# Loading and context preparation taken into the first attention block of a transformer sequence

**Trace summary.** One profiled execution on the slowest core, in us unless ns is written; L12 is line 12 of the kernel. 1 busy time (PEld: TensorE's weight loads), 2 busy tenths in 40 slices (PEclk: granted clock), 3 DMA queues, 4 the chain that ended last, 5 costly groups with the idle time before them and its releaser, 6 DMA issues. The chain is left out here.

```text
span 1913.4 us, 76406 instructions
## 1 busy us (share of the span) xinstructions
PE 1757.8 (92%) x30739; PEld 1329.4 (69%) x30739; DVE 1246.4 (65%) x3218; ACT 1241.8 (65%) x2209; POOL 867.6 (45%) x1852
## 2 busy tenths in 40 slices
PE   3799999999999986999799997999998997999997
PEld 2477776766666663666577765888886775888886
DVE  5699999988778876554477773666662012666765
ACT  3488888887888883332377764666664443677776
POOL 1688887888888863110122222222222222333333
PEclk8799999999999996999799996999998997999999
DMA  7000000000000000000000000000000000011111
GB/s 218 10 9 9 11 10 9 9 10 12 11 12 12 12 9 1 1 0 0 1 3 3 2 3 8 12 10 13 13 9 5 0 0 7 16 24 28 28 24 33
DMA packets 94080, 29.05 MB, mean 15 GB/s; under 512 B 81328, under 2 KB 89584, under 8 KB 93616
## 3 DMA queue, kind: packets, MB, share of 16 engines
q1 hardware_dynamic: 92160, 20.60, 5.2%
q10 hardware_dynamic: 1584, 3.71, 0.6%
HBM read 10.42 MB, written 4.19 MB: 8 GB/s over the span
## 5 line engine op out<-in xcount | busy, mean ns | idle before, releaser
L1092 POOL TENSOR_TENSOR cross_kbd<-cross_kT,consts 128x308 f32<-128x308 f32 (+1 forms) x192 | 117.6, 615 | 534.1 <-PE cross_T L850 527.7
L845 PE MATMUL cross_T<-cross_qT,cross_kbd 32*103 32x128 f32 (+1 forms) x4096 | 321.7, 285 | 0.5 <-ACT cross_oT L982 0.2
L428 ACT ACTIVATE quant_E<-quant_T,qc 128x1024 f32<-128x1024 f32 (+1 forms) x256 | 243.8, 1003 | 71.4 <-PE quant_T L250 36.9
L838 PE MATMUL cross_S<-cross_kbd,cross_qT 32*128 32x308 f32 (+1 forms) x1536 | 278.9, 439 | 6.4 <-DVE cross_mx L1133 4.9
L416 ACT ACTIVATE quant_p<-quant_T,qc 128x1024 f32<-128x1024 f32 (+1 forms) x256 | 258.1, 1013 | 25.1 <-PE quant_T L250 23.4
L588 DVE TENSOR_REDUCE quant_mx<-quant_S 128x8 f32<-128x1024 f32 (+1 forms) x256 | 256.6, 1002 | 10.1 <-PE quant_S L236 8.9
L845 PEld LDWEIGHTS cross_T<-cross_qT,cross_kbd 32*103 32x103 f32 (+1 forms) x4096 | 237.8, 161 | 2.1 <-ACT cross_mT L976 1.0
L1155 DVE TENSOR_REDUCE cross_mx<-cross_S 128x8 f32<-128x616 f32 (+1 forms) x192 | 132.8, 692 | 137.4 <-PE cross_S L838 137.4
L838 PEld LDWEIGHTS cross_S<-cross_kbd,cross_qT 32*128 32x128 f32 x1536 | 119.7, 189 | 117.8 <-issue 112.2
L1133 DVE TENSOR_REDUCE cross_mx<-cross_S 128x8 f32<-128x616 f32 (+1 forms) x192 | 132.3, 689 | 87.3 <-PE cross_S L838 84.8
L882 PE MATMUL cross_O<-cross_E,cross_vz 103*32 103x128 f32 (+1 forms) x5120 | 183.8, 280 | 2.8 <-DVE cross_o L1169 2.7
(11 more groups left out here) (211 smaller groups left out, 4010.5 us busy)
## 6 DMA issues: line engine op xcount, KB each, us to landing
out<-cross_z SPq DMA_DIRECT2D x15, 256.0 KB, 2.3
cross_vz<-cross_vf SPq DMA_DIRECT2D x64, 38.5 KB
quant_kbd<-quant_kT SPq DMA_DIRECT2D x64, 32.0 KB, 1.9
quant_kbd<-quant_kT SPq DMA_DIRECT2D x64, 19.2 KB, 1.8
mats<-in_mats ACTq DMA_DIRECT2D x1, 1216.0 KB, 8.6
cross_vz<-cross_vf SPq DMA_DIRECT2D x32, 26.0 KB
cross_vz<-cross_vf SPq DMA_DIRECT2D x32, 25.5 KB
L_ff_w<-in_L_ff_w ACTq DMA_DIRECT2D x3, 256.0 KB, 16.2
```

What stands on the lines that cost most here:

```text
L428: nc.scalar.activation(unit(E, t, u).rearrange("p (j x) -> p j x", j=2), ST[u][0:c.RT, :, 0:c.NCH * N], ACT.Exp, scale=c.scale[0:c.RT]).th ...
L838: last = nc.tensor.matmul(S[:, g, 0:COLS], q_of(b, j), k_of(b, j), start=True, stop=True)
L845: nc.tensor.matmul(ST[u][0:RT, g, t * N:(t + 1) * N], k_of(b, j)[:, c0:c0 + RT], q_of(b, j), start=(t == 0), stop=False, skip_group_check= ...
```

**Old kernel.**

- time, median of 3 runs: 1928.9 us (1924.46 to 1933.36)
- the profiled execution: 1915.23 us
- its span: 1913.4 us
- PE busy: 1757.8 us (92%)
- DVE busy: 1246.4 us (65%)
- ACT busy: 1241.8 us (65%)
- POOL busy: 867.6 us (45%)
- mean granted TensorE clock: 0.951

**Reference program.**

```python
def _attn(x, ctx, wq, wk, wv, wo, bo, dq, dk, dv, dw):
    ...
    sim = jnp.einsum('bhid,bhjd->bhij', _fq(q, dq, 128.0, 8), _fq(k, dk, 128.0, 8)) * SCALE
    attn = jax.nn.softmax(sim, axis=-1)
    out = jnp.einsum('bhij,bhjd->bhid', _fq(attn, dw, 0.0, 8), _fq(v, dv, 128.0, 8))
    ...
h1 = _ln(x, ln1_g, ln1_b)
x = _attn(h1, h1, a1_wq, ..., d_w1) + x          # self half
h2 = _ln(x, ln2_g, ln2_b)
x = _attn(h2, context, a2_wq, ..., d_w2) + x     # context half
h3 = _ln(x, ln3_g, ln3_b)
x = a * gelu(g) @ ff_w2 + ff_b2 + x
```

**Patch.**

`load` is gone. Its work is issued inside `quant_attentions`: x is loaded in four quarters and only the statistics of the first 16 sequences stand ahead of the pipeline; those of the other 48 are found in steps -6 to -1. The first four weight matrices are loaded apart from the rest. The context's raw transposes are ten jobs of four tiles in steps 6, 10, ... 42, the normalised ones ten jobs in steps 50, 54, ... 86, all through bank P and with a copy by ScalarE; VectorE finds the context's statistics in steps 2 to 40 and GpSimd alone normalises the tiles in steps 46 to 84. The feed-forward weights share the memory of the context's rows, and are loaded ahead of group 24 by SyncE. The two value buffers share memory too, and are cleared for the context half slot by slot.

```diff
-    CHAINS = ((40, 0, 32), (72, 32, 64))
+    CHAINS = ((None, 0, 16), (0, 16, 64), (40, 0, 32), (72, 32, 64))
+    XC, JOBS = 4, (CT + 3) // 4
...
+        vall = sb("vz", [128, SLOTS, 4 * stages[0].VW], BF16)
+        vz = [vall[:, :, 0:4 * c.VW].rearrange("p s (r x) -> p s r x", r=4) for c in stages]
...
+        def context_job(t):
+            j = (t - 6) // 4 if t < 50 else JOBS + (t - 50) // 4
+            return j if t % 4 == 2 and (0 <= j < JOBS if t < 50 else j < 2 * JOBS) else None
...
+            def wait_p_free(t, context=False):
                 wait_projection_copied(t - 1)
+                if context and (j := context_job(t)) is not None:
+                    pe.wait_ge(*s_chT.at(j + 1))
...
+                if t == T0:
+                    pe.wait_ge(*s_scaled.at(1))
+                if t == -2:
+                    pe.wait_ge(*s_more.at(32))
+                    nc.tensor.matmul(ST[1][:, 1, 0:D], vec('L3_xattn_bv').broadcast_to([128, 128]), mat('L3_Wo'),
+                                     start=True, stop=True).then_inc(*s_l3.up())
...
+                if (j := context_job(t)) is not None:
+                    wait_p_free(t)
+                    if j == 0:
+                        pe.wait_ge(*s_ctx.at(32))
+                        pe.wait_ge(*s_tail.at(1))
+                    if j >= JOBS:
+                        pe.wait_ge(*s_cn.at(min(CT, 4 * (j - JOBS + 1))))
+                    for i in range(4 * (j % JOBS), min(CT, 4 * (j % JOBS + 1))):
+                        last = nc.tensor.transpose(P[:, i % 4 * 128:i % 4 * 128 + 128], cN[:, i, :], T['ident'])
+                    last.then_inc(*s_ch.up())
...
+            for n in FIRST:
+                act.dma_start(T[n][:, :], packed[n]).then_inc(*s_w.up(16))
+            act.dma_start(T['mats'][:, 0:4 * D], packed['mats'][:, 0:4 * D]).then_inc(*s_w.up(16))
+            act.dma_start(T['rows'][:, :], packed['rows']).then_inc(*s_more.up(16))
+            act.dma_start(T['mats'][:, 4 * D:], packed['mats'][:, 4 * D:]).then_inc(*s_more.up(16))
...
+                if (j := context_job(t)) is not None:
+                    act.wait_ge(*s_ch.at(j + 1))
+                    at, end = job_cols(j)
+                    nc.scalar.activation(T['ctxT' if j < JOBS else 'chT'][:, at:end], P[:, 0:end - at],
+                                         ACT.Copy).then_inc(*s_chT.up())
...
+            for n in range(XC):
+                sp.dma_start(X[:, n * q * D:(n + 1) * q * D].rearrange("p (b d) -> p b d", d=D),
+                             x[n * q:(n + 1) * q, :, :].rearrange("b t d -> t b d")).then_inc(*s_xin[n].up(16))
+            sp.dma_start(cN[:, 0:CT - 1, :], cflat[0:(CT - 1) * 128, :].rearrange("(t p) d -> p t d", p=128)
+                         ).then_inc(*s_ctx.up(16))
+            sp.dma_start(cN[0:CREST, CT - 1, :], cflat[(CT - 1) * 128:FLAT, :]).then_inc(*s_ctx.up(16))
...
+                if g == 24:
+                    sp.wait_ge(*s_ch.at(2 * JOBS))
+                    for n in LATER:
+                        sp.dma_start(T[n][:, :], packed[n]).then_inc(*s_later.up(16))
...
+                if (g := group_at(t, -8)) is not None and g + SLOTS >= NGRP // 2 and g < NGRP // 2:
+                    pool.wait_ge(*s_pv.at(4 * (g + 1)))
+                    nc.gpsimd.memset(vall[:, g % SLOTS, 0:4 * stages[1].VW].bitcast(F32), 0.0).then_inc(*s_vzero.up())
...
+                i = t - 46
+                if 0 <= i < CT:
+                    pool.wait_ge(*s_csh.at(1))
+                    pool.wait_ge(*s_ch.at(JOBS))
+                    nc.gpsimd.tensor_scalar(cN[:, i, :], cN[:, i, :], crs[:, i:i + 1], csh[:, i:i + 1], ALU.mult,
+                                            ALU.add).then_inc(*s_cn.up())
...
-            shifts(0, B)
+            x_stats(0, 16)
+            x_variances(0, 16)
+            dve.wait_ge(*s_w.at(64))
...
+            dve.wait_ge(*s_rs.at(1))
+            shifts(0, 16)
+            dve.wait_ge(*s_r.at(3))
+            for m in 'qkv':
+                nc.vector.tensor_scalar(mat('a1_w' + m), mat('a1_w' + m), T['L0q1_r' + m], None, ALU.mult)
+            nc.vector.reciprocal(T['L0q1_ic'], T['L0q1_c'])
+            nc.vector.reciprocal(T['L0q2_ic'], T['L0q2_c']).then_inc(*s_scaled.up())
...
+                if -6 <= t < 0:
+                    x_stats(16 + 8 * (t + 6), 24 + 8 * (t + 6))
...
+                i = t - 2
+                if i == 0:
+                    dve.wait_ge(*s_ctx.at(32))
+                    dve.wait_ge(*s_tail.at(1))
+                if 0 <= i < CT:
+                    nc.vector.bn_stats(cst[:, 6 * i:6 * i + 6], cN[:, i, :]).then_inc(*s_cst.up())
...
-def load(nc, T, x, ctx, packed):
...
-        load(nc, T, x, ctx, packed)
-        quant_attentions(nc, T, (
+        quant_attentions(nc, T, x, ctx, packed, (
...
```

More of the change, by code:

```diff
@@ L36 @@
         'L2_xattn_b2', 'L3_xattn_bo', 'L3_xattn_gamma', 'L3_xattn_beta']
+LATER = ('L0_ff_w1', 'L0_ff_w2', 'L2_ff_w1', 'L2_ff_w2', 'L0_b1', 'L2_b1')
 SCALARS = ['L0_xattn_d_q1', 'L0_xattn_d_k1', 'L0_xattn_d_v1', 'L0_xattn_d_w1',
@@ L84, in __init__, with quant_attentions @@
         self.VW = 640 if self.own else self.NCH * D
-def quant_attentions(nc, T, stages):
+def quant_attentions(nc, T, x, ctx, packed, stages):
     NG, KR, HPG = 4, 32, 4
@@ L94, in quant_attentions @@
     T0, T1 = -11, NI + 6
-    CHAINS = ((40, 0, 32), (72, 32, 64))
+    CHAINS = ((None, 0, 16), (0, 16, 64), (40, 0, 32), (72, 32, 64))
+    XC, JOBS = 4, (CT + 3) // 4
+    cN = T['later'][:, 0:CT * 128].rearrange("p (t d) -> p t d", d=128)
+    cflat = ctx.rearrange("b t d -> (b t) d")
+    FIRST = ('consts', 'vecs', 'scal')
     es = ExitStack()
@@ L116, in quant_attentions @@
         vn = sb("vn", [128, SLOTS, 4, D], BF16)
-        vz = [sb(f"vz{i}", [128, SLOTS, 4, c.VW], BF16) for i, c in enumerate(stages)]
+        vall = sb("vz", [128, SLOTS, 4 * stages[0].VW], BF16)
+        vz = [vall[:, :, 0:4 * c.VW].rearrange("p s (r x) -> p s r x", r=4) for c in stages]
+        cst, cme, crs, csh = (sb(n, [128, CT * w]) for n, w in (("cst", 6), ("cme", 1), ("crs", 1), ("csh", 1)))
+        cvar = sb("cvar", [128, 2 * CT])
         mx = sb("mx", [128, 6, NG, HPG])
@@ L147, in quant_attentions @@
         s_vzc = [sem(f"v_spread_by_dma{i}") for i in range(SLOTS)]
-        s_zero = sem("k_zeroed")
+        s_zero, s_vzero = sem("k_zeroed"), sem("v_zeroed")
+        s_ctx, s_w, s_more, s_later = sem("context_in"), sem("first_weights_in"), sem("more_weights_in"), sem("later_weights_in")
+        s_xin = [sem(f"x_in{i}") for i in range(XC)]
+        s_r, s_scaled, s_l3, s_bias = sem("deltas_inverted"), sem("weights_scaled"), sem("bias_projected"), sem("bias_ready")
+        s_tail, s_cst, s_cvar, s_cln = sem("context_tail"), sem("context_stats"), sem("context_variances"), sem("context_logs")
+        s_crs, s_csh, s_cn = sem("context_deviations"), sem("context_shifts"), sem("context_normed")
+        s_ch, s_chT = sem("context_transposed"), sem("context_copied")
         s_st, s_var, s_lnv, s_rs = sem("stats_found"), sem("variances"), sem("log_of_variances"), sem("deviations")
@@ L195, in rows_of, with chains_for, job_cols @@
             return X[:, (b % B) * D:(b % B + 1) * D]
-        def chain_before(b):
-            return 0 if b < B else 1 + sum(b - B >= first for t, first, end in CHAINS[1:])
+        def chains_for(b):
+            return 1 + max(i for i in range(2 * (b // B), 2 * (b // B) + 2) if b % B >= CHAINS[i][1])
+        def context_job(t):
+            j = (t - 6) // 4 if t < 50 else JOBS + (t - 50) // 4
+            return j if t % 4 == 2 and (0 <= j < JOBS if t < 50 else j < 2 * JOBS) else None
+        def job_cols(j):
+            return 512 * (j % JOBS), min(FLAT, 512 * (j % JOBS + 1))
         def v_spread(g):
@@ L290, in wait_projection_copied @@
                     pe.wait_ge(*s_rnd.at(3 * g + 3))
-            def wait_p_free(t):
+            def wait_p_free(t, context=False):
                 wait_projection_copied(t - 1)
+                if context and (j := context_job(t)) is not None:
+                    pe.wait_ge(*s_chT.at(j + 1))
                 if inside(t - 5):
@@ L297, in _ @@
             for t in range(T0, T1):
+                if t == T0:
[4 more added lines that the diff above has]
+                                     start=True, stop=True).then_inc(*s_l3.up())
                 if t == -1:
                     pe.wait_ge(*s_clear.at(2))
+                if t == 0:
+                    pe.wait_ge(*s_bias.at(1))
+                    pe.wait_ge(*s_scaled.at(2))
                 if t == 4:
@@ L336, in _ @@
                 if (g := x_group(t)) is not None:
-                    wait_p_free(t)
+                    wait_p_free(t, True)
                     pe.wait_ge(*s_xn.at(4 * (g + 1)))
@@ L418, in probs, with deviations @@
                                      scale=c.scale[0:c.RT]).then_inc(*s_e2.up())
+            def deviations(i):
+                t, first, end = CHAINS[i]
```

(106 more changed lines are left out.)

156 lines of the change are left out of this document (removed).

**Predicted.** Bounds: the wait for the shifts before the fill, then TensorE, busy 78.6 of 80 us in the self half. Terms -32.6 + 4 + 2 + 13.2 + 1 = -12.4 us gave 1916.5 us, range 1900 to 1931 us.

**Effect.** Run time stayed within half a per cent, down by 0.33%.

The changed kernel takes 1917.27 us (median of 18 runs, 1914.6 to 1922.88) against 1925.11 us before on the same chips (18 runs, 1915.66 to 1933.36). The medians lie 7.8 us apart; the ratio of the runs is 0.9967, 95% interval 0.9953 to 0.9981, which is 6.4 us faster (3.7 to 9.0 us), within half a per cent. The first three runs of the kernel before, at 1928.9 us, lay 4 us above its median in all runs.

A forecast was written before the change was run, and what follows sets the result against it.

The forecast's parts named there:

- faster by over half a per cent: Whole kernel: chance 0.57 that the change makes it faster by over 0.5%; within 0.5% had 0.31.
- The earlier start: Ahead of the first normalisation: shifts come at about 18 us instead of 50.63 us, 32.6 us gained.
- 6 us back in the fill: Fill: 4 us for the other statistics of x and 2 us for the first key spread's later issue.
- the statistics of x: Six fill steps: the other 48 cost VectorE 9.4 us, about half hidden behind projections, +4 us.
- the queue of SyncE: Fill: the first key spread, asked for at about 26 us, waits behind loads issued until 29.4 us, +2 us.
- The jobs: Pipeline: 78 context transposes cost TensorE 0.17 us each, 13.2 us in all, nearly all without slack to hide it.
- Statistics and normalisation "mostly into gaps": Pipeline: 39 context statistics (VectorE, 7.6 us) and 39 normalisations (GpSimd, 16.8 us) cost 1 us more together.
- 14.2 us for all of it: Context preparation in the pipeline: 13.2 us for transposes plus 1 us for statistics and normalisations.
- The forecast's rival, that all additions sum: Engine ring with little slack: 13.2 + 7.6 + 16.8 us and 6 us in fill against 32.6: 1941 us; slower 0.12.

**Why the prediction came out near in time and half wrong in what it said.**

The forecast was 1916.5 us, 12.4 us below the kernel before; measured were 1917.27 us, but only 6.4 us below by the ratio (7.8 us by the medians). That the two absolute times agree within 0.8 us is luck: the kernel before is 1925.1 us over 18 runs and not the 1928.9 us of the first three, from which the forecast subtracted, and it subtracted too much by about as much. The chance put on faster by over half a per cent, 0.57, was too high: the ratio is 0.9967.

In what follows an item is one sequence in one of the two attentions, 128 in all, and a job is four transposes of context tiles into the one bank that the projections use too, with a copy by ScalarE; ten raw jobs lie in the first attention, the ten normalised ones in steps 50 to 86, across the change from the first to the second.

**The earlier start: right.** The forecast took 32.6 us for the earlier shifts and gave 6 us back in the fill, 26.6 us net. The shifts came 35.0 us earlier (50.63 to 15.66 us), 7.9 us went back in the fill, and the first item was 27.1 us ahead. Of the 7.9 us, the forecast had named the statistics of x and the queue of SyncE: the keys were ready at about 26.8 us, the key spread was issued at 30.42 us, when the context's rows had been issued, and the first scores waited for it. It had not named that the first four normalisations on GpSimd took 5.09 us instead of 1.73 us. Nor had it counted on what lies behind the two attentions: 1192.4 us instead of 1196.5 us. Why that part is shorter was not taken apart.

**The jobs: the step that failed.** The forecast priced them as TensorE's time, 78 transposes of 0.17 us, 13.2 us in all. The transposes did take that, 0.60 us for four, but this was not the price. A job holds the only projection bank until ScalarE has copied it, and ScalarE first has two exponentials and a logarithm to do. TensorE was idle ahead of the next projection once in each job, 7.7 us in the eight jobs of items 5 to 37 and nothing before, and a raw job cost 1.18 us (179.3 against 169.9 us over these 32 items). Three runs show it: with the copy reading another memory, so that the bank was free, and every transpose and copy kept, those 32 items took 171.4 us, 0.19 us a job, and the kernel 1909.89 us; with one transpose of four the wait grew and the kernel was no faster (1931.39 us); with the copy moved to VectorE the waits ahead of the projection fell from 7.7 to 3.6 us, those for VectorE's maxima rose from 2.0 to 6.6 us, and the 32 items stayed at 179.4 us. Ten raw jobs at 1.18 us come to 12 us, where the forecast had 6.6 us for their 39 transposes; the ten normalised ones cost 5 to 8 us by an estimate further down, against 6.6 us. So the 13.2 us were too low, and of the right order for a reason that the runs refute.

**Statistics and normalisation "mostly into gaps", 1 us: half right.** VectorE's statistics did go into gaps: without the jobs, but with the statistics, the 32 items took 169.5 us, as long as without either. GpSimd's normalisations did not. They delay its part of the maximum. Over about items 45 to 89 TensorE waited for it for 9.9 us, against 4.8 us before and 2.6 us with the normalisations alone left out. Without them the kernel took 1911.98 us, 5 us less than the changed one, and items 45 to 89 took 234.4 us instead of 243.4.

**The main cause of the outcome**, then: with nothing of the context prepared in the pipeline the kernel took 1894.95 us (4 runs), 30 us less than before, 27 us of it from the start and about 3 us from the part behind the attentions. The context's preparation, spread over a pipeline whose engines wait for each other, gave 22 us back (1917.27 us with it), by a bank held for a slow copier and a delayed maximum, not by the work added to TensorE. Of the 20.2 us between the two traces, 9.8 us lie in items 5 to 37, where only raw jobs and statistics were added, 4 us in items 37 to 45 and 10.1 us in items 45 to 89; behind those the changed kernel is about 4 us shorter. The forecast had 14.2 us for all of it. The single costs do not add up to the 22 us: statistics with the jobs gave back 17 us (1911.98 us), statistics with the normalisations 22 us (1916.57 us), all of it together 22 us. Part of that is clock: the runs without the jobs had a median granted clock of 0.950, those of the changed kernel and of the one without normalisations 0.958. That the two waits also overlap is likely, but no run shows it. The forecast's rival, that all additions sum, did not come true either; its terms give 1928.9 - 32.6 + 6 + 37.6 = 1939.9 us, not the 1941 us that it states.

**The low clock is noise in every single comparison, and not what the 22 us are**: the version with nothing of the context prepared was granted less of the full clock than the changed kernel, not more (0.93 against 0.96 over items 45 to 89). In the changed kernel TensorE is held up for over a microsecond at a time around items 40, 60 and 68, and each of these times a stretch at the lower clock level (1.2 of 2.4 GHz) begins; behind a wait of 1.32 us that ends at 417.7 us none does. Windows before and in one such stretch:

```profile
381.50:392.50 11.00, 8.48 (x236) 6.56 (x235) 7.99 (x15) 8.20 (x11) 9.79 (x23) 1.00 0.05 9
392.80:399.80 7.00, 7.00 (x127) 5.61 (x127) 4.04 (x8) 3.83 (x7) 6.16 (x14) 0.52 0.11 12
```

TensorE was busy for 8.48 of 11 us, and the next 7 us were granted at 0.52. The two traces of the unchanged kernel give its price: from 0.98 to 0.92 over items 45 to 89 is about 28 us more at the low clock, for 9.5 us, so 0.34 us for each. (The 25 runs of the kernel before come near it: by their mean clocks they take 0.29 us more for each.) Brought to full clock with that (an estimate), items 45 to 89 take 222 us before (granted 0.98), 222 us with the start alone (0.93), 230 us with jobs and no normalisations (0.97), 232 us with normalisations and no jobs (0.89), 231 us with normalisations and jobs that leave the bank free (0.92), and 237 us with both (0.96). So the costs stand without the clock, and there they add up in part: the normalisations cost 7 to 10 us, the jobs 5 to 8 us, and freeing the bank is worth as much as leaving the jobs out. Which of the stalls brings a long stretch at the low clock in a given execution is not settled.

The Trainium skill, "TensorE: Matmul & The Clock Gate", section "What's actually happening", has the clock set by how busy TensorE has been recently. These windows agree in direction: TensorE waits, then the clock is halved.

**What to carry to other kernels.**

Price work that is put into a full pipeline by how long it holds what the next stage needs, here a PSUM bank until the copying engine reaches it in its own order, and only then by the busy time it adds. An engine that is busy for 85% of the time still delays a short step on the critical path if the new work stands ahead of that step. When a block is dissolved into a pipeline, run the version with the moved work left out: it says what the start is worth and what each moved part may cost. And look at the granted clock of both sides before a difference of some microseconds is read as the price of the work: here 0.950 against 0.958 hid about 10 us.

**What the runs showed of the hardware.**

- Less work on TensorE can make a kernel slower: with three of four context transposes left out it took 1931.39 us (10 runs, clock 0.941 to 0.952) against 1917.27 us. The wait ahead of a projection was longer, 1.08 us instead of 0.93 us, and the granted clock lower (0.954 to 0.961 in the changed kernel): about 34 us more at the low level, some 12 of the 14 us at 0.34 us for each (an estimate). Why the clock was lower is open.
- One kernel's executions lie up to 19 us apart without any change of work: 1915.7 to 1934.3 us before. Items 5 to 37 took 169.9 us in both traces; the difference lies where the clock drops.
- One of the first four normalisations on GpSimd took 3.57 us, from 16.64 to 20.21 us, in place of 0.45 us, and the same 3.57 us stands in all seven traces with the earlier start. VectorE's clear of 128 x 3072 words lies inside it (17.28 to 19.90 us), but that is not shown to be the cause: in the kernel before, the same clear (51.58 to 54.20 us) ran beside two such normalisations of 0.45 us each. The Trainium skill, "SBUF — State Buffer", section "SBUF: two separate sides", has VectorE and GpSimd share a port pair that an instruction holds to its end, on VectorE's side one in a two-port mode or with two inputs from SBUF. A clear has no input, and whether this one ran in such a mode no trace here shows. What held GpSimd is open.
- The clock column reads 1.00 for 20 to 50 us in the changed kernel, while a 512-column projection took 2.07 us there (23.32 us) and 1.10 us later (146.50 us): the trace's first clock record lies at about 52 us, and a stretch ahead of it is shown as full. The mean clocks of the two kernels, 0.951 and 0.959, can't be compared for that; those of the kernels with the earlier start can be compared with each other.
